# An expert kernel of two layers: sorted tokens scattered back per tile, with the experts' subtractions and the first sorted tile's operands moved

### What is the reference?

```python
x = x + L0_xattn(layernorm(x), ctx)
x = x + L0_ffn(layernorm(x))      # scores -> 4 of 8 groups -> 6 of 32 experts, weights normalised
x = x + L1_xattn(layernorm(x), ctx)
x = x + L1_ffn(layernorm(x))
# L1_ffn, T = 2048, C = 256, H = 512, E = 8:
logits = x_ @ router.T;  idx = argmax(logits, -1)
y  = down[idx] @ (silu(gate[idx] @ x_) * (up[idx] @ x_))          # per token
ys = silu(x_ @ w_gate_s.T) * (x_ @ w_up_s.T) @ w_down_s.T         # shared, all tokens
return y + ys
```

### What does the change do?

`sorted_x` rows become 257 wide; the last column is the token's number, and unused slots carry numbers from 2048 up. In the sorted phase VectorE turns this column into integers for each tile, and GpSimd scatters each tile's result at once to `expert_out` in token order. At the end four plain loads replace the 16 indirect gathers, and the four stores no longer wait for each other. At the end of layer 1's expert phase SyncE loads the first two sorted tiles, ScalarE copies and GpSimd subtracts the gate and up weights of tile 0. In both expert phases GpSimd makes the low parts of the hidden units 2 to 9 instead of VectorE, and steps of choosing are spread over units 2 to 9. The counting products use another PSUM bank, come after the gate and up products of unit 5, and are copied out by ScalarE. Chunk 1 is loaded and split earlier, and the square-root call comes after the router's copy.

```diff
+        sorted_rows = ctx_stage[:, 0:2 * WIDE].rearrange("p (t d) -> p t d", d=WIDE)
...
-        sorted_x = nc.dram_tensor("sorted_x", (TILES * P, DIM), F32, kind="Internal").ap()
-        sorted_y = nc.dram_tensor("sorted_y", (TILES * P, DIM), F32, kind="Internal").ap()
+        sorted_x = nc.dram_tensor("sorted_x", (TILES * P, WIDE), F32, kind="Internal").ap()
+        expert_out = nc.dram_tensor("expert_out", (TOK + P, DIM), F32, kind="Internal").ap()
...
+                    SHARED_UNITS = cfg["shared"] * BLK
+                    SINGLE = min(-(-(SHARED_UNITS - 2) // ROUND) * ROUND + 2, UNITS)
+                    HELPED = range(2, 10)
+
+
+                    COUNTED = 5
+
...
+                        sp.dma_start(raw[1], packed[1, :, :]).then_inc(sem["raw1"], 16)
...
+                        if ahead is not None:
+                            for done in sent:
+                                sp.wait_ge(done, 16)
+                            ahead[0](sp)
...
+                            nc.gpsimd.iota(rows[:, :, DIM], pattern=[[P, NT]], base=0, channel_multiplier=1,
+                                           allow_small_or_imprecise_dtypes=True).then_inc(sem["token"], 1)
...
+                        def low_weights(j, par):
+                            pool.wait_ge(sem["whi"], j * 2 + (par + 1))
+                            nc.gpsimd.tensor_tensor(w_lo[:, par, :], raw[par], w_hi[:, par, :], ALU.subtract)\
+                                .then_inc(sem["wlo"], 1)
+
+                        for u in HELPED:
+                            if u % BLK == 2 and u > BLK and u < SHARED_UNITS:
+                                low_weights(*divmod(u // BLK + 1, 2))
+                            pool.wait_ge(sem["hhi"], u + 1)
+                            nc.gpsimd.tensor_tensor(hid_lo[:, u % 4, :], hid[:, u % 2, :], hid_hi[:, u % 4, :], ALU.subtract)\
+                                .then_inc(sem["hlo"], 1)
+                        low_weights(1, 1)
+                        if chunks > 4:
+                            with pool.Fori(2, chunks // 2) as j:
+                                for par in range(2):
+                                    low_weights(j, par)
...
+                            ahead[2](pool)
...
-                        nc.scalar.activation(junk[:, :], ones[:, 0:1], ACT.Sqrt)
                         act.wait_ge(sem["rt"], 16)
                         act.wait_ge(sem["pad"], 2)
                         nc.scalar.activation(rt_hi[:, :, 0:E], rt, ACT.Copy).then_inc(sem["rhi"], 1)
+                        nc.scalar.activation(junk[:, :], ones[:, 0:1], ACT.Sqrt)
...
+                        split(0, 1)
...
-                        first_round(act, unit)
+                        if dispatch is not None:
+                            for u in range(2, COUNTED):
+                                unit(0, u)
+                            act.wait_ge(sem["counted"], 1)
+                            nc.scalar.activation(held[:, :, :], bank(0)[:, NT * E:2 * NT * E].rearrange("p (t e) -> p e t", e=E), ACT.Copy)\
+                                .then_inc(sem["taken"], 1)
+                            nc.scalar.activation(gt[:, :, :], bank(0, NT * E).rearrange("p (t e) -> p t e", e=E), ACT.Copy)\
+                                .then_inc(sem["taken"], 1)
+                        first_round(act, unit, COUNTED if dispatch is not None else 2)
                         other_rounds(act, unit)
+                        if ahead is not None:
+                            act.wait_ge(sem["placed"], 1)
+                            act.wait_ge(sem["gu"], UNITS)
...
+                            number = k + u if isinstance(j, int) else None
                             dve.wait_ge(sem["silu"], k + (u + 1))
+                            if number is not None and number - 2 in HELPED:
+                                dve.wait_ge(sem["hlo"], number - 1)
                             nc.vector.tensor_tensor(hid[:, u % 2, :], bank(2 + u % 2), act_g[:, u % 2, :], ALU.mult)\
                                 .then_inc(sem["mul"], 1)
+                            if number in STEPS:
+                                next(choosing, None)
                             if u >= 2:
                                 add(j, u - 2)
+                            if number in HELPED:
+                                return
+                            if number == HELPED.stop:
+                                dve.wait_ge(sem["hlo"], HELPED.stop)
                             dve.wait_ge(sem["hhi"], k + (u + 1))
...
-                            dve.wait_ge(sem["counted"], 1)
-                            link(nc.vector.tensor_copy(held[:, :, :], bank(1)[:, NT * E:2 * NT * E].rearrange("p (t e) -> p e t", e=E)))
-                            nc.vector.tensor_copy(gt[:, :, :], bank(1, NT * E).rearrange("p (t e) -> p t e", e=E))\
-                                .then_inc(sem["taken"], 1)
-                            dve.wait_ge(sem["taken"], 1)
-                            yield
-
...
-                        STEPS = {3: 1, 4: 1, 5: 2, 6: 2, 7: 2} if G else {3: 1, 5: 1, 6: 2, 7: 1}
-                        for u in range(cfg["shared"] * BLK):
-                            for _ in range(STEPS.get(u, 0)):
-                                next(choosing, None)
+                        STEPS = range(2, 10) if G else range(2, 9)
+                        for u in range(SINGLE):
                             unit(u // ROUND, u % ROUND) if u < 2 else unit((u - 2) // ROUND, (u - 2) % ROUND + 2)
                         for _ in choosing:
                             pass
+                        dve.wait_ge(sem["hlo"], HELPED.stop)
                         rest(dve, unit)
                         add(ROUNDS - 1, ROUND - 2)
...
-                            pe.wait_ge(sem["mul"], 2 + 4)
+                            pe.wait_ge(sem["mul"], 2 + COUNTED)
                             pe.wait_ge(sem["picked"], 1)
                             picked = sel[:, :, :].rearrange("p t e -> p (t e)")
-                            nc.tensor.matmul(bank(1)[:, 0:NT * E], earlier, picked, start=True, stop=True)
+                            nc.tensor.matmul(bank(0)[:, 0:NT * E], earlier, picked, start=True, stop=True)
                             for part in (slice(0, DH), slice(DH, P)):
-                                last = nc.tensor.matmul(bank(1)[part, NT * E:2 * NT * E], ones[:, :], picked, start=True, stop=True)
+                                last = nc.tensor.matmul(bank(0)[part, NT * E:2 * NT * E], ones[:, :], picked, start=True, stop=True)
                             last.then_inc(sem["counted"], 1)
-                            pe.wait_ge(sem["taken"], 1)
...
                         if dispatch is not None:
+                            gate_up(0, COUNTED)
                             count()
-                        first_round(pe, unit, 5)
+                            down(0, COUNTED - 2)
+                            pe.wait_ge(sem["taken"], 2)
+                        first_round(pe, unit, COUNTED + (dispatch is not None))
                         other_rounds(pe, unit)
...
-                        with sp.Fori(0, TILES // 2) as r:
-                            for u in range(2):
-                                load(r, u)
-                        for u in range(TILES % 2):
-                            load(TILES // 2, u)
+                        def load(u):
+                            sp.wait_ge(sem["xt"], u + 1)
+                            sp.wait_ge(sem["token"], u - 1)
+                            sp.dma_start(xs[:, u % 2, :], x_slots[u, :, :]).then_inc(sem[f"xs{u % 2}"], 16)
+
+                        for u in range(2, TILES):
+                            load(u)
                         n = NT // OUTS
+                        for par in range(2):
+                            sp.wait_ge(sem[f"y{par}"], 16 * ((TILES + 1 - par) // 2))
+                        for part in range(OUTS):
+                            sp.dma_start(rows[:, part * n:(part + 1) * n, 0:DIM], expert_tiles[:, part * n:(part + 1) * n, :])\
+                                .then_inc(back[part], 16)
                         for part in range(OUTS):
                             sp.wait_ge(sem["sum"], n * (part + 1))
                             sp.dma_start(store[:, part * n:(part + 1) * n, :], xres[:, part * n:(part + 1) * n, :])\
                                 .then_inc(sem["out"], 16)
-                            sp.wait_ge(sem["out"], 16 * (part + 1))
+                        sp.wait_ge(sem["out"], 16 * OUTS)
 
...
-                        run(pool, step)
-                        for par in range(2):
-                            pool.wait_ge(sem[f"y{par}"], 16 * ((TILES + 1 - par) // 2 + 1))
-                        for t in range(NT):
-                            nc.gpsimd.indirect_dma_start(rows[:, t, :], None, sorted_y,
```

(113 more changed lines are left out.)

52 lines of the change are left out of this document (18 added, 34 removed).

### What did one profiled run look like?

The page is one execution under the profiler, slowest core; times in us unless marked ns, Lnnn a source line. Parts: engine busy times, 40 slices in busy tenths (PEclk is TensorE's granted clock), DMA queues, the critical chain, the costliest instruction groups (busy, mean ns, idle before and its releaser), DMA issues. The chain is left out here.

```text
span 2616.9 us, 37958 instructions
## 1 busy us (share of the span) xinstructions
PE 2520.7 (96%) x13304; PEld 1776.5 (68%) x13304; DVE 2091.2 (80%) x2602; ACT 1246.1 (48%) x1774; POOL 1482.1 (57%) x1124
## 2 busy tenths in 40 slices
PE   8999999999999889999999899999999999998795
PEld 6666565656665678888888766666666665656684
DVE  7888888888888487777777788888888888866695
ACT  5555555555554323333333355455555454533393
POOL 5878777877777311111111187687878777760345
PEclk9999999999999999999999999999999999999897
DMA  4122212222221200000000121222131222115112
GB/s 147 45 59 53 63 45 58 63 49 50 63 51 41 72 19 24 24 24 24 24 24 18 47 75 45 55 61 59 45 79 45 59 53 55 45 29 235 47 54 88
DMA packets 118648, 145.09 MB, mean 55 GB/s; under 512 B 63856, under 2 KB 80112, under 8 KB 117488
## 3 DMA queue, kind: packets, MB, share of 16 engines
q1 hardware_dynamic: 113664, 136.10, 19.3%
q0 software_dynamic: 1536, 4.20, 0.5%
q10 hardware_dynamic: 3312, 3.02, 0.3%
HBM read 80.93 MB, written 11.80 MB: 35 GB/s over the span
## 5 line engine op out<-in xcount | busy, mean ns | idle before, releaser
L326 POOL TENSOR_TENSOR L1a_psums<-L1a_psums,L1a_probs 128x512 f32<-128x512 f32 x384 | 479.1, 1293 | 0.0
L326 POOL TENSOR_TENSOR L0a_psums<-L0a_psums,L0a_probs 128x512 f32<-128x512 f32 x384 | 478.8, 1289 | 0.0
L530 DVE TENSOR_REDUCE L1a_row_max<-psum 128x2 f32<-128x2048 f32 x128 | 293.6, 2293 | 59.2 <-PE psum L796 58.9
L530 DVE TENSOR_REDUCE L0a_row_max<-psum 128x2 f32<-128x2048 f32 x128 | 293.5, 2293 | 57.7 <-PE psum L796 57.2
L400 ACT ACTIVATE L0a_probs<-psum 128x1024 f32<-128x1024 f32 x256 | 251.6, 1027 | 105.9 <-PE psum L819 105.7
L400 ACT ACTIVATE L1a_probs<-psum 128x1024 f32<-128x1024 f32 x256 | 251.6, 1027 | 105.1 <-PE psum L819 104.9
L1168 DVE SCALAR_TENSOR_TENSOR xres<-psum,L0e_weights_of,xres 128x256 f32<-128x256 f32 x544 | 225.6, 478 | 22.6 <-PE psum L1379 21.7
L833 PE MATMUL psum<-L1a_probs,L1a_v 128*64 128x512 f32 x1024 | 240.5, 601 | 0.0
L833 PE MATMUL psum<-L0a_probs,L0a_v 128*64 128x512 f32 x1024 | 240.4, 601 | 0.0
L1365 PE MATMUL psum<-xnT_hi,L0e_w_hi 128*128 128x512 f32 x544 | 215.0, 395 | 9.4 <-DVE L0e_hid L1176 9.4
L1365 PE MATMUL psum<-xnT_lo,L0e_w_hi 128*128 128x512 f32 x544 | 214.6, 394 | 0.0
(11 more groups left out here) (384 smaller groups left out, 6148.6 us busy)
## 6 DMA issues: line engine op xcount, KB each, us to landing
L0a_k_hs<-L0a_k_st SPq DMA_DIRECT2D x64, 256.0 KB, 3.6
L1a_k_hs<-L1a_k_st SPq DMA_DIRECT2D x64, 256.0 KB, 3.7
L0a_raw<-in_attention SPq DMA_DIRECT2D x33, 384.0 KB, 3.4
L1a_raw<-in_attention SPq DMA_DIRECT2D x33, 384.0 KB, 3.4
L1weights<-in_sorted SPq DMA_DIRECT2D x2, 6144.0 KB, 20.6
L0a_q_hh<-L0a_q_hh SPq DMA_DIRECT2D x64, 128.0 KB, 2.3
L1a_q_hh<-L1a_q_hh SPq DMA_DIRECT2D x64, 128.0 KB, 2.3
ctx_stage<-in_experts SPq DMA_DIRECT2D x19, 384.0 KB, 3.0
```

What stands on the lines that cost most here:

```text
L326: nc.gpsimd.tensor_tensor(psums[:, h, :], a, probs[:, h, kv, :], ALU.add).then_inc(sem["acc"], 1)
L530: nc.vector.reduce_max(row_max[:, qt, 0:33:32], psum[:, 0:4 * BANK].rearrange("p (h k) -> p h k", h=2), axis=AX.X).then_inc(sem["max"], 1)
```

### How long did it take before?

| what | value |
|---|---|
| time, median of 3 (lowest, highest) | 2612.82 us (2611.64, 2613.31) |
| the profiled execution, its span | 2618.82 us, 2616.9 us |
| TensorE busy | 2520.7 us, 96% |
| VectorE, ScalarE, GpSimd busy | 80%, 48%, 57% |
| granted TensorE clock, mean | 0.985 |
| start of layer 0's experts, 880 to 960 us: TensorE busy | 67.2 of 80 us |
| layer 1's experts, 2390 to 2410 us: TensorE busy, granted clock | 14.05 of 20 us, 0.83 |
| change of phase, 2450 to 2470 us: TensorE busy, granted clock | 9.22 of 20 us, 0.61 |
| sorted tiles, 2490 to 2570 us: TensorE, VectorE busy | 80.0, 73.6 of 80 us |
| moved by DMA from 2370 to 2390 us | 305 GB/s at a share of 0.76 of the engines |

### What was predicted before the run?

The prediction took TensorE, busy for 96% of the span, as the bound, with gains only in its waits. Terms of 9, 5, 4, 4 and 1 us sum to 23 less; with 1 us taken off, it forecast 2591 us (2582 to 2602).

### Faster or slower?

Faster: a run takes 1.2% less time than it did.

The changed kernel took 2581.6 us (median of four, 2581.05 to 2583.84) against 2612.23 us before, 30.6 us less. The ratio is 0.9883, with a 95% interval of 0.987 to 0.9897. The profiled execution had a span of 2579.2 us.

What follows compares the result with a forecast made beforehand.

Steps and rivals of the forecast that it cites:

- The end: After the last tile: 28.8 us of gathers and stores become one scatter, loads and stores of about 19.5 us, 9 less.
- The change of phase: Between layer 1's experts and the sorted tiles: first tile's rows and low weights ready, waits of 4.6 and 2.9 us, 5 less.
- the things for which it took 1 us off: Sorted loop's added VectorE copy, GpSimd's slower subtractions, and its scatters and two large subtractions ending late: 1 us given back.
- Layer 1's counts: Layer 1's experts: TensorE's 4.6 us wait for VectorE's copy of the counts, taken by ScalarE behind unit 5's products, 4 less.
- Layer 0's experts: 9.4 us of waits for a VectorE full of choosing; eight subtractions of 0.69 us leave it, steps spread: 4 less.
- The earlier chunk and router work give 1: Start of the expert phases: earlier chunk and router work together gain 1 us.
- The rival that I named: Sorted tiles: added copy and scatters' buffer release slow 23 tiles by 1.5 us each, 34 in all, about 2624; slower: 0.02.

### Why was the prediction right in direction and too small?

The forecast was 2591 us (2582 to 2602), a gain of 22; the kernel took 2581.6 us, a gain of 30.6, just past the range. The main cause of the outcome is that TensorE lost several waits in the two expert phases, and with them the low clock that followed some of them: 19.0 of the 30.6 us. With the sorted phase and its readiness changed, but the expert phases as before, the kernel took 2600.6 us, and with the expert phases changed too 2581.6. The forecast had 9 us for the expert phases, so the shortfall lies there. In its sum every wait was priced by its own length, and the clock had no term. Between those two kernels the time at 1.2 GHz in the expert phases fell from 23.9 to 6.8 us, which is worth up to 8.5 us (an estimate: half of the difference, since wide products start 0.43 us apart there and 0.23 at 2.4 GHz).

- **The end: right.** I said that 16 indirect gathers and their stores would give way to one last scatter, four loads and four stores, for 9 us. With the sorted phase changed alone the kernel took 2603.4 us, 8.0 less than before. From the last result to the end it went from 28.8 us to 19.6, and to between 18.2 and 20.5 in the other kernels with the new end. The sorted tiles themselves took 0.5 to 1.2 us longer; at the last one the chain shows why, GpSimd issues a scatter in front of its subtraction.

- **The change of phase: too large.** I counted 5 us for ready rows and weights; adding that alone brought 2.9. The waits for the load and for the weights went, but TensorE then waited 5.2 us. GpSimd's subtraction of the first tile's weights had been put at the end of the expert phase. It ended 2.9 us after TensorE's last product there, and the sorted phase starts when all engines have finished. The forecast named this (two large subtractions that may end after the shared units) among the things for which it took 1 us off.

- **Layer 1's counts: right mechanism, too small.** TensorE waited 4.6 us for VectorE's copy of the counts, and I took 4 us for giving the copy to ScalarE. Putting the old way back cost 7.5 us, but only 5.3 of them in layer 1's experts; 2.2 are in layer 1's attention, whose code is the same, where the clock was low for 10.2 us instead of 3.4. The 5.3 are a wait of 3.4 us and 1.9 us of slower products behind it. I left out the clock: in the trace of before, the first of the 12 products behind that wait starts at 2398.23 us and the down products behind them at 2403.37, 5.1 us for work that takes 2.8 at full clock. The granted clock was 0.50 from 2398 to 2403 us, which is 1.2 GHz. The Trainium skill, "TensorE: Matmul & The Clock Gate", Part 1, gives 427 ns and 216 ns from start to start of products of this width at 1.2 and 2.4 GHz; this case shows 0.43 us and 0.23 us, so the low level agrees, and at the high one products start further apart here.

- **Layer 0's experts: right size, wrong half.** I said that GpSimd's taking of eight subtractions and the spreading of the steps would give 4 us. The stage became 5.3 us shorter. The spreading did most of it: with the old bunched placing it was 3.5 us longer again. With the subtractions given back to VectorE the kernel was no slower (1.8 us faster, which is within the noise), and the stage was 0.5 us shorter. What VectorE saves there, TensorE does not get: its 5 us of waits only change their name. Whether the subtractions help with the bunched steps was not tried, and 1.8 us of the stage are not assigned.

- **The step that failed: "The earlier chunk and router work give 1".** This term of the sum was the most undersized: the runs give it 5.9 us or more. Putting the load of chunk 1 back behind 6 MB of other weights cost 2.6 us. The entries into the experts became 3.3 us shorter with the change, and putting the router's start back made them 4.4 us longer (8.2 in the whole time, the rest of it in code that is the same). I read the start as ScalarE's affair. But TensorE waits there for the router's low part, which VectorE made behind four statistics and ScalarE's table load of 1.28 us. The wait went from 2.2 to 1.6 us. That is only 0.6 us, but in layer 0 the clock then stayed up: from the first router product to the first gate product it took 5.8 us before (886.45 to 892.28) and 4.2 us after (885.64 to 889.87). So 1.6 of the 2.2 us gained at this entry are clock. At layer 1's entry the gain was 1.1 us: 0.5 from the shorter wait, and 0.5 from four products of the attention's end that met the low clock before and not after. The router's products there had full clock in both.

- **The rival that I named** (a slower sorted loop, 1.5 us a tile) did not come: 23 tiles took 120.3 us before and 121.5 after.

The parts, each taken alone: 8.0 for the sorted phase and the end, 2.9 for readiness, 7.5 for the counts, 3.9 for the placing, 2.6 for the chunk, minus 1.8 for the subtractions, and 4.4 (by stages) to 8.2 (by time) for the start. They sum to 27.5 to 31.3 against 30.6, and that nearness is in part luck. The 7.5 and the 8.2 hold 2.2 and 3.8 us from stretches whose code is the same, and the parts do not simply add. In layer 1's experts the changed kernel took 71.9 us, with the old placing 70.2, with the old counts too 75.4, and with everything there as before but the sorted phase's readiness 81.0. The last step, chunk 1, the subtractions and the router's start together, is 5.6 us, where chunk 1 and the subtractions taken alone give 2.5 and minus 2.3 in this stage. What the old counts and the late chunk cost together was not separated. 1.5 us of the difference between the traces lie in layer 1's attention, whose code is unchanged: the clock was low for 3.4 us in both, but in dense products before (from 1495.2 us) and among the first transposes after (from 1474.7).

### What carries over to other kernels?

When TensorE is busy for 96% of the time, list every wait of it, also those of 2 us, and price each one with a range: its own length, and that length plus the products behind it at the low clock. Look at what an engine does in front of the one small operand that TensorE waits for: a table load and four statistics that nobody needed yet cost more here (3.3 to 4.4 us at the entries) than the eight large subtractions that were moved. Work taken off a full engine is worth nothing until the trace shows that the wait behind it ends sooner. And work made ready ahead of a change of blocks must itself end before the engine that it serves runs dry: here it ended 2.9 us later, and the change waited for it.

### What did the runs show of the hardware?

- The clock can fall after short waits. At layer 0's entry a wait of 2.2 us was followed by 1.2 GHz from 887.7 to 891.1 us (0.88 as the mean from 880 to 890), and one of 1.6 us was not (1.00). All four kernels with the old start of the router had it. Of the six with the new one, one had low clock in this entry, before the wait. The length of the wait does not decide it alone: at layer 1's entry of the kernel before, the products after a wait of 2.1 us started 0.23 us apart, at full clock. Views by stretch of the kernel before and of the changed one (stretch, length, busy time of PE, PEld, DVE, ACT, POOL, then clock, DMA share, GB/s):

```profile
880.00:890.00 10.00, 6.66 (x37) 5.58 (x36) 7.28 (x24) 3.65 (x7) 0.88 (x3) 0.88 0.05 15
890.00:900.00 10.00, 10.00 (x55) 8.20 (x54) 2.32 (x5) 5.26 (x9) 0.00 (x0) 0.95 1.03 327
```

```profile
880.00:890.00 10.00, 7.37 (x43) 6.39 (x44) 6.62 (x22) 3.16 (x6) 0.97 (x4) 1.00 0.21 58
890.00:900.00 10.00, 10.00 (x57) 8.29 (x56) 4.18 (x9) 7.20 (x12) 1.49 (x1) 1.00 1.08 299
```

- Code that is the same took 2.2 to 2.8 us longer in some executions, with a longer low clock: 1.2 GHz for 10.2 instead of 3.4 us in the first 30 us, or at the start of layer 1's attention.
- Plain loads and stores with 1 KB pieces moved 332 to 385 GB/s from 2568 to 2578 us, where the indirect gathers with their stores had moved 156 GB/s (2590 to 2617 us of before): the gathers were bound by GpSimd's issue, 1.25 us each.
- At a change of blocks TensorE started 2.3 us after GpSimd's large subtraction ended (in eight kernels), and 0.3 us after VectorE's last addition ended at the change from layer 0's experts to layer 1's attention.
- One profiled execution can differ from the timed ones: that of before took 6.6 us more than the median, and its layer 1's experts 6.2 to 8.1 us more than in two kernels with the same code there.
